# Decoder layer on one core: x1 statistics and norms of the last batch moved into the first feed-forward batch, squares all on ScalarE, mixing products in a row

**Profile.** The page is one execution under the profiler, slowest core; times in us unless marked ns, Lnnn a source line. Parts: engine busy times, 40 slices in busy tenths (PEclk is TensorE's granted clock), DMA queues, the critical chain, the costliest instruction groups (busy, mean ns, idle before and its releaser), DMA issues.

```text
span 632.3 us, 11887 instructions
## 1 busy us (share of the span) xinstructions
PE 611.9 (97%) x4401; PEld 386.7 (61%) x4401; DVE 436.3 (69%) x776; ACT 221.2 (35%) x438; POOL 330.6 (52%) x337
## 2 busy tenths in 40 slices
PE   5999999999999999999799999999999999999996
PEld 4776787768867787667655464455654555544444
DVE  4868866886778777887987855678456775565434
ACT  6344331343034312467425611157201472113310
POOL 4179675869576965847743232442324521346333
PEclk9999999999999999999799999999999999999999
DMA  6703312321215114342082145420453000520001
GB/s 204 196 19 102 101 35 100 116 83 45 104 27 168 37 65 120 101 114 56 24 187 40 19 67 101 133 50 14 67 102 122 28 0 1 100 66 34 0 1 66
DMA packets 96927, 47.63 MB, mean 75 GB/s; under 512 B 71808, under 2 KB 80768, under 8 KB 96896
## 3 DMA queue, kind: packets, MB, share of 16 engines
q1 hardware_dynamic: 95696, 46.69, 27.9%
q10 hardware_dynamic: 1200, 0.53, 0.3%
HBM read 35.68 MB, written 11.53 MB: 75 GB/s over the span
## 4 chain that ended last, share of the span: by engine, by line
PE 87%; DVE 4%; ACT 3%; POOL 3%; DMA 1%; issue 1%; SPq 0%; POOLq 0%; DVEq 0%; ACTq 0%
PE bank L881 25%; PE bank L1442 13%; PE bank L895 13%; PE bank L796 8%; PE bank L1453 7%; PE bank L1540 6%; PE bank L1402 3%; PE bank L1478 2%; PE bank L1407 2%; PE bank L811 1%; PE bank L1462 1%; DMA xy<-in_x_dram 1%; PE bank L1423 1%; PE bank L1488 1%; PE bank L1505 1%
## 5 line engine op out<-in xcount | busy, mean ns | idle before, releaser
L881 PE MATMUL bank<-x2t_hi,wgu 128*128 128x512 f16 x384 | 145.7, 379 | 0.0
L881 PE MATMUL bank<-x2t_lo,wgu 128*128 128x512 f16 x384 | 145.5, 379 | 0.0
L665 POOL TENSOR_TENSOR fu_lo<-fu,fu_hi 128x512 f16<-128x512 f32 x48 | 56.1, 1169 | 122.1 <-ACT fu_hi L756 122.0
L895 PE MATMUL bank<-wdn,fu_hi 128*128 128x512 bf16 (+1 forms) x204 | 73.5, 367 | 0.0
L895 PE MATMUL bank<-wdn,fu_lo 128*128 128x512 bf16 (+1 forms) x204 | 73.5, 366 | 0.0
L1280 POOL TENSOR_TENSOR rs<-ss_e,neg_half 128x16 f32<-128x16 f32 x16 | 48.5, 3034 | 40.5 <-DVE ss_e L1678 40.5
L762 ACT ACTIVATE th<-bank,tanh_scale 128x512 f32<-128x512 f32 x48 | 32.9, 686 | 103.1 <-PE bank L881 103.0
L881 PEld LDWEIGHTS bank<-x2t_hi,wgu 128*128 128x128 f16 x384 | 37.5, 98 | 47.1 <-issue 3.8
L881 PEld LDWEIGHTS bank<-x2t_lo,wgu 128*128 128x128 f16 x384 | 37.6, 98 | 42.8
L1257 POOL TENSOR_TENSOR raw<-raw,magic 128x512 f32<-128x512 f32 x36 | 50.8, 1411 | 12.6 <-DVE magic L1621 12.6
L1065 DVE SCALAR_TENSOR_TENSOR tu<-th,bank 128x512 f32<-128x512 f32 x48 | 32.7, 681 | 22.6 <-ACT th L762 22.6
(11 more groups left out here) (214 smaller groups left out, 1399.6 us busy)
## 6 DMA issues: line engine op xcount, KB each, us to landing
xy<-in_x_dram SPq DMA_DIRECT2D x32, 256.0 KB, 4.2
x_scratch<-xy SPq DMA_DIRECT2D x16, 256.0 KB, 2.8
x1n<-x_scratch SPq DMA_DIRECT2D x16, 256.0 KB, 3.9
out_dram<-y SPq DMA_DIRECT2D x16, 256.0 KB, 2.0
raw<-in_L_ffn_gate_w_dram SPq DMA_DIRECT2D x12, 256.0 KB, 2.7
raw<-in_L_ffn_up_w_dram SPq DMA_DIRECT2D x12, 256.0 KB, 2.9
raw<-in_L_ffn_down_w_dram SPq DMA_DIRECT2D x12, 256.0 KB, 2.6
x1b<-x_scratch SPq DMA_DIRECT2D x48, 64.0 KB, 2.5
```

The costliest lines, as they stand in the source:

```text
L665: nc.gpsimd.tensor_tensor(fu_lo[:, f, :], fu[:, f % 2, :], fu_hi[:, f, :], ALU.subtract).then_inc(flo_done, 1)
L881: mm = nc.tensor.matmul(bank[first_bank + f % 2][:], wgu[:, w, k, f * P:(f + 1) * P], xt[:, k, :], start=(k + q == 0), stop=(k == K - 1 an ...
L895: mm = nc.tensor.matmul(bank[4 + t % 2 + h][:, cols], fa[:, f, t * P:(t + 1) * P], wdn[:, f, cols], start=(f + q == 0), stop=(f == FT - 1 ...
```

**Old kernel.**

- median of three runs: 633.7 us (633.28 to 634.39)
- the profiled execution, its own time: 634.36 us
- span of its profile: 632.3 us
- TensorE busy: 611.9 us, 97%
- VectorE busy: 436.3 us, 69%
- GpSimd busy: 330.6 us, 52%
- ScalarE busy: 221.2 us, 35%
- TensorE in the chain of waits that ended last: 87%

**Task.**

```python
# 1: linear attention with decay, 16 heads of 32, gated group norm
x = _layernorm(x + _L0_attn_ref(x, ...))              # x1 = norm(x + og @ Wo)
# 2: mixing of x1 with an attention built from ctx alone
query, key = ctx @ Wq.T + bq, ctx @ Wk.T + bk
attention = softmax(query @ key.T)
x = _layernorm(x + x @ attention.T)                   # x2; the sum runs over positions
# 3: gated feed-forward, weights rounded to float8 values, inner size 1536
gate, up = silu((x @ gate_w8) * gate_scale), (x @ up_w8) * up_scale
x = _layernorm(x + ((gate * up) @ down_w8) * down_scale)
```

**Modification.** In `last_batch()`, the mixing product of a tile ("xm_ps") and the rest of its stage ("xm_x2") become stages of their own, all four mixing products alternate with the output products, and x2 tile 3 is turned after output product 3. "stats" and "norm" of the last attention batch leave the list; they run after the stages of feed-forward tiles 9 to 14 of batch 0. All 24 squares run on ScalarE; four of them ran on GpSimd. Four buffers are declared in another order, and the waits of the loads and of the y3 buffer follow the moved norms.

```diff
@@ -317,12 +317,15 @@
                     ("X", "x1t_lo", 0, 1), ("X", "en", 2, 3), ("norm_factors", b, g), ("prep", b, 5), ("out_part", b, 0),
                     ("X", "x1t", 2, 3), ("out_part", b, 1), ("X", "soft", 2, 3), ("X", "x1t_lo", 2, 3),
                     ("X", "at", 0, 1), ("X", "at", 2, 3), ("out_part", b, 2), ("X", "xm_ps", 0),
-                    ("turned_back", b, g), ("ot_hi", b, g), ("ot_lo", b, g), ("prep", b, 6),
-                    ("out", b, 0), ("X", "squares", 0), ("X", "xm_x2", 0), ("stats", b, 0), ("prep", b, 7), ("prep", b, 8),
-                    ("out", b, 1), ("stats", b, 1), ("norm", b, 0), ("X", "squares", 1), ("X", "xm", 1),
-                    ("X", "squares", 2), ("X", "xm", 2), ("X", "squares", 3), ("X", "xm", 3),
-                    ("out", b, 2), ("stats", b, 2), ("norm", b, 1), ("X", "x2t", 0, 1), ("X", "norms"), ("X", "x2t", 2, 3),
-                    ("out", b, 3), ("X", "scales"), ("stats", b, 3), ("norm", b, 2), ("norm", b, 3)]
+                    ("turned_back", b, g), ("ot_hi", b, g), ("ot_lo", b, g), ("prep", b, 6), ("X", "xm_ps", 1),
+                    ("X", "squares", 0), ("X", "xm_x2", 0), ("out", b, 0), ("prep", b, 7), ("X", "xm_ps", 2), ("X", "xm_x2", 1),
+                    ("out", b, 1), ("X", "squares", 1), ("prep", b, 8), ("X", "xm_ps", 3), ("X", "xm_x2", 2),
+                    ("X", "squares", 2), ("out", b, 2), ("X", "xm_x2", 3), ("X", "x2t", 0, 1), ("X", "squares", 3),
+                    ("X", "x2t", 2), ("X", "norms"), ("out", b, 3), ("X", "x2t", 3), ("X", "scales")]
+
+
+            LAST_X1 = {9: [("stats", 0)], 10: [("norm", 0), ("stats", 1)], 11: [("norm", 1)], 12: [("stats", 2)],
+                       13: [("norm", 2), ("stats", 3)], 14: [("norm", 3)]}
 
             def run(eng, stage, x_stage, inner_tile, down_tile, tail=None):
                 for st in first_batch_start():
@@ -354,11 +357,11 @@
                         later_loads()
                     elif st == ("X", "en", 2, 3):
                         second_ctx()
-                    elif st == ("X", "x2t", 2, 3):
+                    elif st == ("X", "x2t", 3):
                         second_x1()
                     elif st[0] != "X":
                         stage(*st)
-                loop()
+                loop(stage)
 
 
         with ExitStack() as ph:
@@ -395,10 +398,10 @@
             fu_hi, fu_lo = s2("fu_hi", [P, FT, N], F16), s2("fu_lo", [P, FT, N], F16)
 
             th, tu, fu = s2("th", [P, 2, N]), s2("tu", [P, 2, N]), s2("fu", [P, 2, N])
-            y3 = s2("y3", [P, C, D])
-            down_b = s2("down_b", [P, D])
             x1b = s2("x1b", [P, K, N])
             tb = s2("tb", [P, K, N])
+            down_b = s2("down_b", [P, D])
+            y3 = s2("y3", [P, C, D])
 
             xw_loaded, cn_loaded = sem("xw_loaded"), sem("cn_loaded")
             sc_loaded, xb_loaded, down_loaded = sem("sc_loaded"), sem("xb_loaded"), sem("down_loaded")
@@ -406,7 +409,7 @@
             out_stored = [sem(f"out{t}_stored") for t in range(C)]
             xw_ps, xwh_done, xw_done = sem("xw_ps"), sem("xwh_done"), sem("xw_done")
             const2, norms_done = sem("const2"), sem("norms_done")
-            sq_pool, sq_act = sem("sq_pool"), sem("sq_act")
+            sq_act = sem("sq_act")
             sc_step, sqrt_done, scales_done, wdn_done = sem("sc_step"), sem("sqrt_done"), sem("scales_done"), sem("wdn_done")
             x1b_loaded = [sem(f"x1b{k}_loaded") for k in range(K)]
             x2_stored = [sem(f"x2{t}_stored") for t in range(C)]
@@ -426,7 +429,6 @@
 
 
             SQ = 2 * 3 * K
-            SQ_ACT = 4
             SQ_ORDER = list(range(FT - 1)) + list(range(FT + 8, 2 * FT)) + list(range(FT - 1, FT + 8))
             SQ_RAW = FT - 1 + FT - 8
 
@@ -531,6 +533,9 @@
                         if i + 1 < B:
                             for st in X_STAGES[f]:
                                 x_stage(i + 1, st)
+                        if i == 0:
+                            for name, t in LAST_X1.get(f, []):
+                                stage(name, B - 1, t)
                 tail(B - 1, 0)
                 tail(B - 1, 1)
 
@@ -604,13 +609,11 @@
                     load_x1(1)
                     load_x1_blocks(1)
 
-                def loop():
-                    sp.wait_ge(x1_ready, B * C)
+                def loop(stage):
+                    sp.wait_ge(wo_ps, 1 + B * C)
                     sp.dma_start(down_b[:], down_s.rearrange("(a n) -> a n", a=1).to_broadcast([P, D])
                                  ).then_inc(down_loaded, 16)
 
-                    for s in x1_stored:
-                        sp.wait_ge(s, 16 + 16 * B)
                     for i in range(B):
                         if i + 2 < B:
                             load_ctx(i + 2)
@@ -618,6 +621,10 @@
                         if i + 1 < B:
                             for t in range(C):
                                 turn_x2(i + 1, t)
+                                if i == 0 and t != 1:
+                                    stage("norm", B - 1, max(t - 1, 0))
+                        if i == 0:
+                            stage("norm", B - 1, C - 1)
                         if i + 2 < B:
                             load_x1(i + 2)
                         for t in range(C):
@@ -644,10 +651,6 @@
                         nc.gpsimd.memset(half[:], 0.5).then_inc(const2, 1)
                         nc.gpsimd.memset(one[:], 1.0).then_inc(const2, 1)
                         pool.wait_ge(const2, 3)
-                    elif st[0] == "squares":
-                        pool.wait_ge(og_done, 1 + B * G)
-                        dst, w = sq_piece(st[1])
-                        nc.gpsimd.tensor_tensor(dst, w, w, ALU.mult).then_inc(sq_pool, 1)
                     elif st[0] in ("xm", "xm_x2"):
                         rstd_op(mv2, ve2, rstd2, st[1], mv2_ready, ve2_ready, rstd2_ready, b * C + st[1] + 1)
                     elif st[0] == "norms":
@@ -700,7 +703,7 @@
                                                  ACT.Copy, scale=(-1.0, 1.0)[i]).then_inc(xwh_done, 1)
                     elif st[0] == "squares":
                         act.wait_ge(og_done, 1 + B * G)
-                        for n in range(*share(SQ_ACT, SQ, st[1])):
+                        for n in range(*share(0, SQ, st[1])):
                             dst, w = sq_piece(n)
                             if n >= FT - 1:
                                 act.wait_ge(ot_done, B * G)
@@ -778,10 +781,7 @@
                     pe.wait_ge(const2, 3)
                     pe.wait_ge(og_done, 1 + B * G)
                     for n in range(SQ):
-                        if n < SQ_ACT:
-                            pe.wait_ge(sq_pool, n + 1)
-                        else:
-                            pe.wait_ge(sq_act, n - SQ_ACT + 1)
+                        pe.wait_ge(sq_act, n + 1)
                         i, f4, k = SQ_ORDER[n] // (3 * K), SQ_ORDER[n] // K % 3, SQ_ORDER[n] % K
                         for f in range(4):
 
@@ -1090,6 +1090,9 @@
                     n = i * C + t + 1
                     dve.wait_ge(down_loaded, 16)
                     dve.wait_ge(out_stored[t], 16 * (i + 1))
+                    if i == 0 and t >= 2:
+                        for old in range(t - 2, 2 * t - 3):
+                            dve.wait_ge(x1_stored[old], 16 + 16 * B)
                     if last_tile(i, t):
                         dve.wait_ge(x2k_ready, n)
                         for h, cols in enumerate(HALVES):
```

More of the change, by code:

```diff
@@ L341, in run @@
                 else:
-                    pipeline_with_tails(x_stage, inner_tile, down_tile, tail)
+                    pipeline_with_tails(stage, x_stage, inner_tile, down_tile, tail)
             def run_loads(sp, stage, first_loads, later_loads, second_ctx, second_x1, loop):
@@ L518, in pipeline, with pipeline_with_tails @@
                 schedule(x_stage, inner_tile, down_tile, B - 1, None)
-            def pipeline_with_tails(x_stage, inner_tile, down_tile, tail):
+            def pipeline_with_tails(stage, x_stage, inner_tile, down_tile, tail):
                 for i in range(B):
```

**Estimate beforehand.** TensorE, dense from the first feed-forward product (319.67 us before), was taken as the bound; 312.8 + 4.4 + 2.3 put that start at 319.5 (318.1 at full clock, 320.5 at low). Forecast 633.0 us, range 631.3 to 635.1.

**Outcome.** New time over old: 1.0057, so slower.

| | before | after |
|---|---|---|
| median, 6 runs each | 633.89 us (633.28 to 634.57) | 637.58 us (636.71 to 638.2) |
| ratio after / before | | 1.0057, 95% interval 1.0044 to 1.007 |
| the profiled execution, its own time | 634.36 us | 637.36 us |
| span of its profile | 632.3 us | 635.3 us |

The change made the kernel slower by about 3.7 us, and the two profiled spans differ by 3.0 us: the profiled execution of before took 0.47 us more than the median of its kernel, that of the changed kernel 0.22 us less. Four marks on TensorE divide that. The first fence is the timeline of the kernel before, TensorE: start us, duration us, then the instructions. The first line is the first mixing product of the passage, the second the first feed-forward product of batch 1, the third the first context product of batch 2's mixing stage, the fourth the last product of the kernel.

A forecast was written before the change was run, and what follows sets the result against it.

The forecast's parts named there:

- the last term: Moved x1 statistics and norms: some 6 us of VectorE work falls in its idle time and costs TensorE nothing.
- the exposed turn: Before the first feed-forward product: turn, high part, low part and handovers of x2 tile 3 stand uncovered, some 2.3 us.
- Product 3: Last output product of the passage into the feed-forward: 4.4 us at mixed clock, following TensorE's column sums.
- The column sums: TensorE's sums in the passage: end with the last square near 312.8 us, before just ahead of 313.7.
- The sum itself: Start of the first feed-forward product: 312.8 + 4.4 + 2.3 = 319.5 us, against 319.67 before.
- the case of a full clock: First feed-forward product starts at about 318.1 us if TensorE's clock is full, instead of 319.5.
- way to slower: Clock stays at 1.2 GHz through output product 3 and the turn, exposed 2.3 us added: 634.9 us; slower had chance 0.22.
- 320.5: Start in us of the first feed-forward product if TensorE's clock is low throughout.
- The gaps: TensorE's waits for normalised x2 tiles in the passage: roughly 2.5 us left instead of 3.8.

**Why the prediction was wrong.**

The measured time is 637.58 us against 633.89 us before, a ratio of 1.0057 (1.0044 to 1.007). The prediction was 633.0 us with a range up to 635.1 us, and gave "slower" a chance of 0.22. Two stretches of TensorE's work are spoken of below: the *passage*, from the first mixing product of the last attention batch to the first feed-forward product, and the *seam*, from the first feed-forward product of batch 1 to the next context product.

**The step that failed** is the last term: that the moved statistics and norms, some 6 us of VectorE, fall "where VectorE has idle time", which "costs TensorE nothing". The term had no row behind it and named no place. The stages were put at fixed places of a queue that VectorE works off in order, and three of them came between the last turn of an x2 tile and the first combination of batch 1. There, in the profile of the changed kernel, stand 0.46 us of norm, 0.96 us of statistics, a wait of 1.50 us for GpSimd's factor and 1.41 us of norm, against two waits of 0.73 and 0.52 us that they replace. Together with an x2 turn that is 1.03 us later, the first combination starts 4.44 us later, and TensorE waits 1.25 and 0.80 us where it had waited for nothing. The seam takes 16.31 us instead of 13.79. **This is the main cause of the measured outcome as the profiles divide it: 2.5 of the 3.0 us by which they differ**, and 1.9 of 2.1 us with a second profile of the changed kernel. With the statistics and norm of the last x1 tile alone moved on into batch 1, the seam took 14.16 us, though the x2 turn ahead of it came later still.

**The run times do not single this cause out.** With that tile's work moved on, the ratio to before was 1.0034. With x2 tile 3 turned ahead of output product 3 and the seam left as it was, it was 1.0013, and with the old order of the passage and the moved work 1.0012. So the exposed turn (x2 tile 3 turned directly ahead of the product that uses it), which the new order makes and the prediction had in its sum, is a second cause of similar size or larger. In the passage it is hidden by what the move wins there; at the seam nothing stood against the loss.

**A part of the seam's loss is a late transfer.** The x2 turns go through DRAM and share SyncE's queue with the x1 stores. With one store put behind the turns the last turn came 0.73 us sooner and the seam shrank by 0.72 us; both waits of TensorE stayed. Nearly the same shift, 0.65 us, appeared between two profiles of the changed kernel itself, so it may be chance, and why the turn is late stays open. By an estimate from five profiles, in which the seam shrank one for one with an earlier turn, the turn makes about 1.0 of the 2.5 us, and the work 1.5.

**The exposed turn was foreseen, and rightly priced.** The prediction put 2.3 us between the end of output product 3 and the first feed-forward product; measured were 2.13 (317.98 to 320.11). Product 3 was put at 4.4 us and took 4.40. The column sums were to end with the last square, at 312.8; the last square ended at 312.97, but the sums only when product 3 started, at 313.58. So the first feed-forward product came at 320.11, not 319.5 us, and not ahead of the 319.67 of before. The sum itself moved that start by 0.2 us only, which would make 633.5 us; the 633.0 of the forecast leans on the case of a full clock, and the 634.9 of its way to slower is more than the 0.8 us that its own 320.5 gives. With x2 tile 3 turned ahead of product 3 the passage took 26.47 instead of 28.22 us. With the move alone and the old order it took 26.76, against 27.92 before. So the move itself wins 1.2 us in the passage (TensorE's wait for the first x2 tile fell from 1.50 to 0.29 us), and the new order gives back 1.5 us. The prediction had both effects, and a balance near zero.

**The gaps were to shrink from 3.8 to 2.5 us** and came to 3.55 (1.59 and 1.96). Tile 0 was ready in time, but tile 1, expected "by then or soon after" 305.2 us, was normalised at 307.40, and tile 2 at 310.02 instead of about 309. The norm of tile 1 took 1.49 instead of the usual 0.52 us (see the last section), which by that difference, 0.97 us, would account for most of the 1.05 us that were missed (an estimate). What this cost is not shown: the last square ended only at 312.97 us, so the column sums could hardly have ended much sooner.

**The way to slower that was named**, a clock at 1.2 GHz through product 3 and the turn, did not occur: the granted clock averaged 0.80 over 309 to 326 us against 0.72 before, and product 3 took as long as before, with seven of its twelve matmuls at the low level (0.43 us from start to start, except the first) and the last ones at the high level (0.23). The forecast looked for the loss in the passage only, and no rival spoke of the place to which the work went.

With x2 tile 3 turned ahead of product 3 and the last x1 tile's work moved on, both together, the kernel took 633.81 us on a chip where before took 634.08 and the changed kernel 637.17 us. So the two causes together are the loss. The stretch behind the seam, where the last x1 tile's work then lies, takes some 0.4 us more whenever that work is there; what costs them stays open.

**What to carry to other kernels.**

Work that is taken off a crowded stretch must be priced at the place where it is put. List what the in-order queue has to do there before the next instruction that another engine waits for, including the wait for a helper engine's factor, which blocks the queue as busy time does. The helper has an order of its own: here the factor of the moved tile was computed behind another whose input came later, and that made the wait of 1.50 us. The seam between two pipelined batches is a poor place even though VectorE is idle there: in the kernel before it waited 3.5 us for a transfer, but this idle time lies ahead of the turn, and three of the moved stages came behind it. And the last item of a split or transposed input should not be put directly ahead of its use when an independent product can cover the handovers (here 1.5 us of waiting).

**What the runs showed of the hardware.**

The same norm on VectorE (one SBUF tensor in and out, 128x512, float32) took 0.49 to 0.55 us on most occasions (43 of 48 before, 41 of 48 in the changed kernel). The others took 0.67 to 1.53 us, and each of these started while a GpSimd operation of 1.04 us or more was under way. One case, VectorE and then GpSimd:

```profile
305.91 1.49 DVE L956 TENSOR_SCALAR x2n<-x2n,mv,rstd 128x512 f32<-128x512 f32 x1
```

```profile
305.86 1.26 POOL L1266 TENSOR_TENSOR wdn<-raw,magic 128x512 bf16<-128x512 f32 x1
```

GpSimd started 0.05 us earlier, and VectorE ended 0.28 us after GpSimd's end. The norm of x1 tile 3 at 406.26 us (1.48 us) met GpSimd's addition of y (406.19, 1.27 us) in the same way, and all twelve long norms of the two profiles ended 0.27 to 0.29 us behind the GpSimd operation. Where the norm started first, 0.16 to 0.18 us ahead, it kept its 0.52 us, and the GpSimd operation took 1.5 us instead of some 1.3 (three times in each profile, the first before at 95.63 and 95.80 us). This looks like whichever starts second waiting for the first to finish; no run tested it alone. The Trainium skill, "SBUF — State Buffer", section "SBUF: two separate sides", states that GpSimd and VectorE, the latter in a two-port mode or with two SBUF inputs, contend for a shared port pair, which is an exclusive lock held for the whole instruction of the one that starts first. These rows agree with it: about 1 us more on a norm of 0.5 us, while VectorE's additions from PSUM, 14 of which started under such an operation in the two profiles, kept their 0.68 or 0.69 us.

The landing of an x2 turn through DRAM varied by 0.65 us between two profiles of one kernel, and TensorE's wait at the seam with it (1.25 and 0.62 us).
